# Expert stage of a two-layer block: row transposes one step earlier, a ring of eight weight buffers begun in the normalisation, and a few moves at the stage's ends

**Profile.** How to read it: one execution, slowest core, us unless ns; L and a number is a source line. 1 busy time by engine, 2 the same in 40 slices (tenths; PEclk the granted TensorE clock), 3 DMA queues, 4 the chain that set the end, 5 groups by cost and what they waited for, 6 DMA issues and landing times. The chain is left out here.

```text
span 2907.0 us, 34866 instructions
## 1 busy us (share of the span) xinstructions
PE 2593.9 (89%) x11996; PEld 1880.1 (65%) x11996; DVE 1848.2 (64%) x3199; ACT 1258.8 (43%) x1792; POOL 1105.6 (38%) x790
## 2 busy tenths in 40 slices
PE   7979999999978599998489999999999999969946
PEld 4747777788874355554367777777777777745724
DVE  3736666666621444443578888888888788733767
ACT  3522222222200022222257777777777777832522
POOL 0011111111000144444357777677777676850003
PEclk8888999999958799999699999999999999978878
DMA  1011000000000499998500001000100110013000
GB/s 55 0 62 44 30 15 30 30 30 30 24 7 0 147 264 272 266 272 217 189 17 26 26 26 33 26 26 26 27 29 26 27 31 21 12 41 148 0 8 15
DMA packets 87672, 186.76 MB, mean 64 GB/s; under 512 B 12963, under 2 KB 32547, under 8 KB 87024
## 3 DMA queue, kind: packets, MB, share of 16 engines
q1 hardware_dynamic: 72864, 158.47, 17.5%
q0 software_dynamic: 14672, 26.50, 4.3%
HBM read 171.82 MB, written 21.50 MB: 67 GB/s over the span
## 5 line engine op out<-in xcount | busy, mean ns | idle before, releaser
L2597 DVE TENSOR_TENSOR lh_lo<-lh_e,lh_hi 128x1024 fp32r<-128x1024 f32 x256 | 445.1, 1739 | 40.6 <-ACT lh_e L2390 40.4
L2503 POOL TENSOR_TENSOR lh_acc<-lh_acc,lh_e 128x512 f32<-128x512 f32 x240 | 361.4, 1506 | 283.9 <-ACT lh_e L2390 274.6
L2506 POOL TENSOR_TENSOR lh_acc<-lh_acc,lh_e 128x512 f32<-128x512 f32 x240 | 376.3, 1568 | 18.8
L2578 DVE TENSOR_REDUCE lh_nmx<-psum 128x1 f32<-128x512 f32 x512 | 333.6, 679 | 75.7 <-PE psum L2200 75.3
L2387 ACT ACTIVATE lh_hi<-psum 128x1024 fp32r<-128x1024 f32 x256 | 262.3, 1025 | 258.0 <-PE psum L2218 257.9
L2381 ACT COPY psum<-lh_mrow 128x1024 f32<-128x1024 f32 x256 | 262.1, 1024 | 5.9
L2390 ACT ACTIVATE lh_e<-psum 128x1024 f32<-128x1024 f32 x256 | 260.9, 1019 | 3.7 <-POOL lh_acc L2506 3.7
L2229 PE MATMUL psum<-lh_hi,la_kv_hl 128*128 128x512 f32 x512 | 243.6, 476 | 0.5 <-ACT lh_cxT L2396 0.5
L1602 PE MATMUL psum<-moe_gu,moe_xgT 128*128 128x384 f32 x512 | 183.1, 501 | 32.1 <-issue 18.2
L2216 PE MATMUL psum<-lh_qh,la_kvT_hi 128*128 128x512 f32 x512 | 202.6, 396 | 0.0
L2230 PE MATMUL psum<-lh_hi,la_kv_hl 128*128 128x512 f32 x512 | 202.5, 395 | 0.0
(11 more groups left out here) (378 smaller groups left out, 5267.2 us busy)
## 6 DMA issues: line engine op xcount, KB each, us to landing
moe_gu<-in_L_ffn_gate_up SPq DMA_DIRECT2D x64, 768.0 KB, 5.7
moe_wd<-in_L_ffn_w_down SPq DMA_DIRECT2D x64, 384.0 KB, 10.9
dn_w<-in_L_attn_W_heads SPq DMA_DIRECT2D x16, 1024.0 KB, 5.4
lh_r<-in_L_xattn_Wq SPq DMA_DIRECT2D x16, 512.0 KB, 3.6
lh_r<-in_L_xattn_Wo SPq DMA_DIRECT2D x16, 512.0 KB, 3.6
lh_r<-in_L_xattn_w_kc_q SPq DMA_DIRECT2D x16, 384.0 KB, 3.2
in_raw_all<-in_ctx SPq DMA_DIRECT2D x16, 256.0 KB, 4.3
ffnw_up<-in_L_ffn_up SPq DMA_DIRECT2D x1, 4096.0 KB, 21.8
```

What stands on the lines that cost most here:

```text
L2503: nc.gpsimd.tensor_tensor(a, a, e[n % 2][:, 0, :], ALU.add).then_inc(S["summing"], 1)
L2506: nc.gpsimd.tensor_tensor(a, a, e[n % 2][:, 1, :], ALU.add).then_inc(S["summed"], 1)
L2578: V.tensor_reduce(nmx[:, t, c:c + 1], src[:, :], AX.X, ALU.max, negate=True).then_inc(S["max_done"], 1)
L2597: V.tensor_tensor(lo[n % 2][:, :, :], e[n % 2][:, :, :], hi[n % 2][:, :, :].bitcast(F32), ALU.subtract).then_inc(S["lo_ready"], 1)
```

**Old kernel.**

| what | value |
|---|---|
| median of 3 runs | 2913.24 us (2908.13 to 2919.37) |
| profiled execution | 2908.74 us, span 2907.0 us |
| TensorE busy over the span | 89% |
| VectorE, ScalarE, GpSimd busy | 64%, 43%, 38% |
| first and last gate/up product | start at 1000.5 and 1371.4 us |
| 1100 to 1350 us: TensorE granted clock | 1.00 |
| 1100 to 1350 us: DMA share | 0.99 to 1.01 per 50 us stretch |
| last sum's addition on VectorE | starts at 1391.10 us |

**Reference program.**

```python
def _L0_ffn_ref(hidden_states, router_w, w_gate, w_up, w_down):
    E, K, F = (64, 8, 192)
    CAP = 128
    logits = xf @ router_w.T                       # xf: 512 x 512
    scores = jax.nn.softmax(logits.astype(jnp.float32), axis=-1)
    topk_w, topk_idx = jax.lax.top_k(scores, K)
    topk_w = topk_w / (topk_w.sum(axis=-1, keepdims=True) + 1e-20)
    ...
    pos = (jnp.cumsum(onehot, axis=0) * onehot).sum(-1) - 1
    valid = pos < CAP
    ...
    gate = jnp.einsum('ech,ehf->ecf', xb, w_gate)  # xb: 64 experts x 128 rows x 512
    up = jnp.einsum('ech,ehf->ecf', xb, w_up)
    hmid = jax.nn.silu(gate) * up
    yb = jnp.einsum('ecf,efh->ech', hmid, w_down)
    ...
    out = jnp.zeros((T, h), yb.dtype).at[slot_token].add(slot_out)

x = x + _L0_xattn_ref(_layernorm(x), ctx_512, ...)
x = x + _L0_attn_ref(_layernorm(x), ...)           # the delta stage
x = x + _L0_ffn_ref(_layernorm(x), ...)            # the expert stage
x = x + _L1_xattn_ref(_layernorm(x), ctx_512, ...)
x = x + _L1_attn_ref(_layernorm(x), ...)
x = x + _L1_ffn_ref(x, ...)
```

**Modification.** The copy of the transposed rows and the gate/up product are taken apart: transposing stays at lag 3, gate/up goes to lag 4, and everything behind it to lag 5. The weights get a ring of eight buffers in a class of its own, and the router's weights and the first four experts' are asked for at the beginning of the normalisation; four more follow at the start of the stage. The loop has eight steps per turn and covers steps 16 to 55. The split of the shares into three bfloat16 parts goes from VectorE to GpSimd. At the end, the first sum is loaded when its own additions are done, without waiting for those of the second.

```diff
-def norm_stage(nc, g, tag, eps, transpose=True):
+def norm_stage(nc, g, tag, eps, transpose=True, prefetch=None):
...
+        @block.sync
+        def _(sp):
+            if prefetch:
+                prefetch(sp)
...
+class ExpertWeights:
+    RING, BEGUN = 8, 4
+    FH, F2 = 96, 384
...
+    def load(self, sp, e, i):
+        sp.dma_start(self.gu[i][:, :, :], self.dram["L0_ffn_gate_up"][bass.ds(e * P, P), :]
+                     .rearrange("p (c n) -> p c n", c=DC)).then_inc(self.loaded[i], 16)
+        sp.dma_start(self.wd[i][:, :, :], self.dram["L0_ffn_w_down"][bass.ds(e * self.FH, self.FH), :]
+                     .rearrange("p (a n) -> p a n", a=2)).then_inc(self.loaded[i], 16)
+
+    def begin(self, sp):
+        sp.dma_start(self.rw[:, :, :], self.dram["L0_ffn_router"].rearrange("(c p) n -> p c n", p=P))\
+          .then_inc(self.rw_loaded, 16)
+        for e in range(self.BEGUN):
+            self.load(sp, e, e)
...
-    XT_LAG, H_LAG = 3, 4
-    LAST = 4
+    XT_LAG, GU_LAG, H_LAG = 3, 4, 5
+    LAST = 5
...
-            first, last = 8, 56
+            first, last = 16, 56
             for s in range(lo, first):
                 body(s)
-            with eng.Fori(first, last, DEEP) as r:
-                for k in range(DEEP):
+            with eng.Fori(first, last, RING) as r:
+                for k in range(RING):
                     body(r, k)
...
-                if a.exists:
-                    wait_before(sp, S["y_ps"], a, DEEP)
...
+                if not a.static or a.e >= weights.BEGUN:
+                    wait_before(sp, S["y_ps"], a, RING)
+                    weights.load(sp, a.e, a.o)
-                if half is None and s == DEEP - 1:
+                if half is None and s == RING - 1:
...
-            for i in range(2):
+            for i, dst in enumerate((g.x, other)):
                 sp.wait_ge(added[i], 16 * E // 2)
-            for t in range(NT):
-                sp.dma_start(g.x[:, t, :], sums[0][t * P:(t + 1) * P, :]).then_inc(sums_loaded[t], 16)
-                sp.dma_start(other[:, t, :], sums[1][t * P:(t + 1) * P, :]).then_inc(sums_loaded[t], 16)
+                for t in range(NT):
+                    sp.dma_start(dst[:, t, :], sums[i][t * P:(t + 1) * P, :]).then_inc(sums_loaded[t], 16)
...
+            pool.wait_ge(S["share_ready"], 1)
+            for k in range(3):
+                part = share_e[:, :, :, k].rearrange("p e t -> p t e")
+                nc.gpsimd.tensor_copy(part, share[:, :, :]).then_inc(S["share_split"], 1)
+                if k < 2:
+                    pool.wait_ge(S["share_split"], 2 * k + 1)
+                    nc.gpsimd.tensor_tensor(share[:, :, :], share[:, :, :], part, ALU.subtract)\
+                        .then_inc(S["share_split"], 1)
+                    pool.wait_ge(S["share_split"], 2 * k + 2)
...
-                a = At(s, half, XT_LAG)
+                a = At(s, half, GU_LAG)
                 if a.exists:
-                    wait_dma(pe, w_loaded, a, per=32)
+                    wait_weights(pe, a)
                     wait_own(pe, S["xgT_ready"], a)
                     wait_before(pe, S["h_ready"], a, 2)
                     for c in range(DC):
-                        last = mm(GU[a.p][:, 0:2 * F], xgT[a.p][:, c, :], gu[a.q][:, c, :],
+                        last = mm(GU[a.p][:, 0:2 * F], xgT[a.p][:, c, :], gu[a.o][:, c, :],
                                   start=(c == 0), stop=(c == DC - 1))
                     last.then_inc(S["gu_ps"], 1)
...
                     nc.scalar.copy(xgT[a.p][:, :, :], XT[a.p][:, :, :]).then_inc(S["xgT_ready"], 1)
+                a = At(s, half, GU_LAG)
+                if a.exists:
                     wait_own(act, S["gu_ps"], a)
...
-            for k in range(3):
-                part = share_e[:, :, :, k].rearrange("p e t -> p t e")
-                c.link(V.tensor_copy(part, share[:, :, :]))
-                if k < 2:
-                    c.link(V.tensor_tensor(share[:, :, :], share[:, :, :], part, ALU.subtract))
...
             dve.wait_ge(S["iotas"], 6)
+            dve.wait_ge(S["share_split"], 5)
...
-        norm_stage(nc, g, "n3", 1e-5)
-        expert_stage(nc, g, dram)
+        with ExitStack() as c2:
+            expert_weights = ExpertWeights(Mem(nc, c2, "moew"), dram)
+            norm_stage(nc, g, "n3", 1e-5, prefetch=expert_weights.begin)
+            expert_stage(nc, g, dram, expert_weights)
```

More of the change, by code:

```diff
@@ L1374, in _, with __init__, expert_stage @@
                 V.tensor_tensor(g.x[:, t, :], g.x[:, t, :], bank[t][:, :], ALU.add).then_inc(S["out_added"], 1)
-def expert_stage(nc, g, dram):
+class ExpertWeights:
+    RING, BEGUN = 8, 4
+    FH, F2 = 96, 384
+    def __init__(self, m, dram):
+        self.dram = dram
+        self.rw = m.sb("rw", [P, DC, 64])
+        self.gu = [m.sb(f"gu{i}", [P, DC, self.F2]) for i in range(self.RING)]
+        self.wd = [m.sb(f"wd{i}", [self.FH, 2, D]) for i in range(self.RING)]
+        self.rw_loaded = m.sem("rw_loaded")
+        self.loaded = [m.sem(f"loaded{i}") for i in range(self.RING)]
+    def load(self, sp, e, i):
[8 more added lines that the diff above has]
+            self.load(sp, e, e)
+def expert_stage(nc, g, dram, weights):
     E, K, F, CAP = 64, 8, 192, 128
@@ L1391, in expert_stage @@
         m = Mem(nc, ctx, "moe")
-        rw = m.sb("rw", [P, DC, E])
-        gu = [m.sb(f"gu{i}", [P, DC, 2 * F]) for i in range(DEEP)]
-        wd = [m.sb(f"wd{i}", [FH, 2, D]) for i in range(DEEP)]
+        rw, gu, wd = weights.rw, weights.gu, weights.wd
+        RING = weights.RING
         logit, score, cut = m.sb("logit", [P, NT, E]), m.sb("score", [P, NT, E]), m.sb("cut", [P, NT, E])
@@ L1405, in expert_stage @@
         onehot = [m.sb(f"onehot{i}", [P, NT, CAP], BF16) for i in range(2)]
-        idx = [m.sb(f"idx{i}", [P, 1], I32) for i in range(DEEP)]
+        idx = [m.sb(f"idx{i}", [P, 1], I32) for i in range(RING)]
         row = [m.sb(f"row{i}", [P, 1], I32) for i in range(DEEP)]
@@ L1409, in expert_stage @@
         place = m.sb("place", [P, 1])
-        w = [m.sb(f"w{i}", [P, 1]) for i in range(DEEP)]
+        w = [m.sb(f"w{i}", [P, 1]) for i in range(RING)]
         xg = [m.sb(f"xg{i}", [P, D]) for i in range(DEEP)]
@@ L1424, in expert_stage @@
         Y = [g.bank[6 + i] for i in range(2)]
-        rw_loaded, xn_stored, sums_begun = m.sem("rw_loaded"), m.sem("xn_stored"), m.sem("sums_begun")
+        xn_stored, sums_begun = m.sem("xn_stored"), m.sem("sums_begun")
         zero_stored = m.sem("zero_stored")
-        w_loaded = [m.sem(f"w_loaded{i}") for i in range(DEEP)]
         gathered = [m.sem(f"gathered{i}") for i in range(DEEP)]
@@ L1431, in expert_stage @@
         own, pool_own = m.sem("own"), m.sem("pool_own")
-        names = """iotas logits exp_in exp_out mask_ready ranks onehot_ready gather_begun add_begun idx_ps found_ready place_ready idx_ready row_ready xt_ps
+        names = """iotas logits exp_in exp_out mask_ready ranks share_ready share_split onehot_ready gather_begun add_begun idx_ps found_ready place_ready idx_ready row_ready xt_ps
             xgT_ready gu_ps th_ready h1_ready h_ready ht_ps hT_ready y_ps y_copied""".split()
@@ L1453, in __init__ @@
                     self.e = s - lag
-                    self.p, self.q = self.e % 2, self.e % DEEP
+                    self.p, self.q, self.o = self.e % 2, self.e % DEEP, self.e % RING
                     self.exists = 0 <= self.e < E
@@ L1458, in __init__ @@
                     self.e = s + (half - lag)
-                    self.p, self.q = (half - lag) % 2, (half - lag) % DEEP
+                    self.p, self.q, self.o = (half - lag) % 2, (half - lag) % DEEP, (half - lag) % RING
                     self.exists = True
@@ L1480, in wait_dma, with wait_weights @@
                 eng.wait_ge(sems[at.q], at.e * (per // DEEP) + (per - (per // DEEP) * (at.q + back)))
+        def wait_weights(eng, at):
+            eng.wait_ge(weights.loaded[at.o], at.e * (32 // RING) + (32 - (32 // RING) * at.o))
         def wait_added(eng, at, back):
@@ L1488, in _ @@
         def _(sp):
-            sp.dma_start(rw[:, :, :], dram["L0_ffn_router"].rearrange("(c p) n -> p c n", p=P)).then_inc(rw_loaded, 16)
             sp.dma_start(xn_rows.rearrange("(t p) d -> p t d", p=P), g.xn[:, :, :]).then_inc(xn_stored, 16)
@@ L1540, in body @@
                     pool.indirect_dma_start(xg[a.q][:, :], None, xn_rows,
-                                            bass.IndirectOffsetOnAxis(idx[a.q][:, 0:1], 0),
+                                            bass.IndirectOffsetOnAxis(idx[a.o][:, 0:1], 0),
                                             bounds_check=TOK - 1, oob_is_err=False)\
@@ L1560, in _ @@
             mm, tr = nc.tensor.matmul, nc.tensor.transpose
-            pe.wait_ge(rw_loaded, 16)
+            pe.wait_ge(weights.rw_loaded, 16)
             for t in range(NT):
@@ L1609, in body @@
                     for k in range(2):
```

(25 more changed lines are left out.)

**Outcome.** The edit saved 1.4% of the run time.

The changed kernel takes 2872.03 us (median of 4 runs, 2860.67 to 2881.63), beside 2911.14 us for the kernel before (4 runs): a ratio of 0.986, with a 95% interval of 0.9817 to 0.9903. The profiled execution took 2869.40 us, its span is 2867.7 us, and TensorE's mean granted clock is 0.919, where it was 0.920.

What follows compares the result with a forecast made beforehand. The prediction took TensorE's own order to bound the expert turns, with DMA allowing 5.4 us a turn. Its terms, 26 + 2 + 2 + 1 - 2 + 1 = 30 us, 28 taken, gave 2885 us, between 2874 and 2901.

Steps and rivals of the forecast that it cites:

- What bounds the turn: Expert stage: TensorE's own order bounds the 5.81 us turn; DMA, though full, does not set the pace alone.
- The size of the wait: Gate/up product behind the copy of transposed rows: removing 0.50 us idle gives 5.3 us a turn, 32 us over 64.
- What DMA would take back: Expert turns: DMA queues need 5.78 us per turn, so 5.4 us is taken instead of 5.3, 26 us gained.
- The ring's lead: Expert weights: eight buffers lead by some 35 us, before about 12.8; the 24 us more last about 50 turns.
- The start: Before the first product: router's weights save about 2 us, share split 2, emptier DMA 1; extra lag costs 2.
- The end: End of the expert stage: the split loads bring about 1 us.
- The sum: Whole kernel: 26 + 2 + 2 + 1 - 2 + 1 = 30 us, of which 28 are taken.
- The rival: Expert turns: full DMA engines keep 5.8 us, only the ends move, about 2911 us; within 0.5% had chance 0.12.

**Why the prediction was right in its direction and too small.**

**The main cause of the measured 39 us is that TensorE no longer waits in each turn for ScalarE's copy of the transposed rows, together with a weight ring deep enough to feed the shorter turn.** First to last gate/up product took 368.5 us before and 327.2 us after. With the gate/up product put back beside its own transposes, and the eight buffers, early loads and all else kept, they took 367.7 us and the kernel 2904.88 us (ratio 0.9984). With the new order and four buffers they took 352.7 us and the kernel 2885.74 us (0.9915). The lag without the deep ring takes 15.8 us from the turns, the ring and the other changes without the lag 0.8 us, all together 41.4 us: the ring is worth little until the order on TensorE is mended, and 25.5 us after.

**What bounds the turn: right, on a weaker ground than was said.** The prediction said that TensorE's order bounds the turn, since the last two products, with no weights left to load, are still 5.78 us apart. In the trace the wait before the first of these two ended with a landing of down weights, so that pair was not free of weights. With the old order put back and eight buffers kept, the last three products were 5.75 and 5.74 us apart with no wait for weights, and the mean turn was 5.84 us.

**The size of the wait: too small, the step that failed and made the gain larger than forecast.** The prediction said "5.81 - 0.50 = 5.3 us a turn", 32 us in all, from the idle time in front of the gate/up product. The turn's floor is 5.10 us, not 5.3, and the mean turn before was 5.85, not 5.81: over 63 turns the order on TensorE gives 368.5 - 63 * 5.10 = 47 us. The distance from the start of the hidden rows' transposes to the start of the next product fell from 0.88 to 0.22 us, and that from the gate/up to the down product from 2.68 to 2.58: 0.76 us a turn. The 0.38 us shown for the transposes hides 0.16 us of the wait, since the next product can start 0.22 us after them; the 0.10 us appear where the product follows without a break. The Trainium skill, page "Perfetto Trace Analysis", section "Tensor Engine Instruction (MATMUL, LD_WEIGHTS)", says that the end of a TensorE instruction in the profile is estimated and not observed. The rows here agree: 0.38 us of transposes and a successor 0.22 us after their start.

**What DMA would take back: right in size, and mostly in kind.** The prediction took 5.4 us a turn in place of 5.3, which is 6 us over the stage. With down loads of 64 KB the turns took 321.7 us, 5.11 us each, so DMA costs the changed kernel 327.2 - 321.7 = 5.5 us. It takes them through the transfers without a deeper ring, as was said: gathers land 9.6 us after their issue against 5.4 with the small loads, and TensorE waited for them nine times, 4.9 us in sum. The weights fell behind, as was said too ("by up to 0.45 us a turn"; 5.78 - 5.3 is 0.48): the down weights asked for from 1020 to 1060 us landed in 9.5 us, and those from 1250 to 1300 us in 26.2, about 0.4 us more with each turn (an estimate, 16.7 us over some 45 turns). What was wrong is the pace: the prediction read packets that fill 5.78 us of 16 engines per turn as DMA's shortest turn. The same bytes went through at up to 302 GB/s with a share of 1.05, where before it was 265 to 273 GB/s with 0.99 to 1.01; from 980 to 985 us the kernel before had moved 423 GB/s, weights and stores, at a share of 1.02; and with a fifth less traffic the share was still 0.94 to 0.95. A turn asks for 67.47 MB / 43 = 1.57 MB (1100 to 1350 us, before), which at 5.10 us is 308 GB/s: the queues moved 284 to 302, and that they fell short of what was asked for is the likely reason why the weights' landing grew; no run varied this alone. The Trainium skill, "Perfetto Trace Analysis", section "Identifying the Most-Contended Engine", advises to judge DMA by how far the memory's bandwidth is used and not by the engines' occupancy. This trace agrees that occupancy misleads: shares of 1.01, 1.02 and 1.05 went with 273, 423 and 302 GB/s.

**The ring's lead: right in kind.** The prediction said that eight buffers turn 12.8 us of lead into some 35 us, enough for a landing that gets later. The down weights' landing went from 11.0 to 17.3 us in the middle of the stage and to 27.1 at most, and no product waited for weights. The lead is six turns and 0.6 us, 31 us at 5.10 us a turn (an estimate), so eight buffers were deep enough for these 64 experts with some 4 us to spare. With four buffers and the new order the lead was two turns and 0.6 us, the landing 11.7 us, and TensorE waited 32 times, 20.9 us in sum.

**The start: wrong sign.** The prediction had 3 us of gain before the first product: 2 from the router's weights, 2 from the share split, 1 from an emptier DMA at the first gather, less 2 for the extra lag. The router's product started 2.3 us sooner, as said. The split gave 0.7 us and not 2: VectorE was free of it, but its six additions for the ranks took 3.06 us instead of 1.52 while GpSimd split the shares. The router's product was 1.9 us shorter, which was not forecast, with its first part at a granted clock of 1.00. The extra lag cost 0.7 us between the first row transposes and the first product (2.6 us instead of 1.9). More than all this was lost at the gather, which landed 9.9 us after its issue instead of 3.7, so that the first product came 2.1 us later (44.1 against 42.0 us after the normalisation began). The queues were full of the loads of experts 4 to 7 and of the stores behind them. With four buffers, where these loads come later, the gather landed in 3.5 us and the first product came at 37.5 us; with eight buffers and the loads held back until the gathers were issued, it also came at 37.5.

**The end: about as said.** From the last gate/up product to the next normalisation it was 1.3 us less, where 1 was said for loading the first sum on its own. No run takes this change back alone; with the lags put back and the split loads kept the stretch was 0.9 us shorter than before.

**The sum.** Forecast: 26 in the turns, 3 at the start, 1 at the end, of which 28 were taken. Traced: 41.4, -2.1 and 1.3, which is 40.6 us; the unchanged stretches gave 1.9 and took 3.3. The turns gave 15.4 us more than forecast, all of it from the size of the wait (47 us for 32, less 5.5 us of DMA for 6), and the start gave 5.1 us less. The second error hid a third of the first, and it is luck that the median is only 2 us below the range. The rival, that full DMA engines would hold the turn at 5.8 us, did not happen. With four buffers the turn was 5.60 us, but there it was the landing time against a short lead that held it and not the rate: the same traffic took 5.19 us a turn with eight.

**What to carry to other kernels.**

Take the worth of removing a wait on TensorE from the distance between starts: start to start with the wait, less the distance that the same pair has where nothing is waited for. A DMA share near 1 is not by itself a limit. Look whether landings get later from turn to turn: at a share of 0.98 to 1.00, with eight buffers and the old order, the down weights stayed at 7.5 to 10.8 us, and at 1.05 they grew from 9.5 to 26.2. Then count how many turns the ring's lead will last, and which transfers have no ring to hide behind. When loads are moved forward, look at what small transfer on the path, such as a gather or the first store of a sum, stands behind them.

**What the runs showed of the hardware.**

- The DMA share went from 0.99 to 1.05 of the 16 engines while the rate rose from about 270 to 302 GB/s for the same mix of weights, gathers and additions; another mix, weights and stores, moved 423 GB/s at a share of 1.02.
- Where a turn of 5.10 us asked for an estimated 308 GB/s and the queues moved 284 to 302, the weights' landing grew from 9.5 to 26.2 us over some 45 turns, while gathers and additions stayed at 9.3 to 10.4 us.
- A gather's rows were there 3.7 us after its issue when the loads had just ended, 5.4 us at 241 to 248 GB/s, and 9.2 to 10.4 us at 264 to 302 GB/s (medians of stretches of 40 us or more). The additions took 5.5 us at the lower of these two rates and 9.1 to 10.3 us at the higher.
- The split of the shares on GpSimd took 1.30 us for a conversion of 128x256 elements and 0.85 us for a subtraction, where VectorE took 0.73 and 0.61. Beside it, VectorE's six additions for the ranks took 3.06 us in the changed kernel, where they took 1.52.
